# FFN 0's down products: one fp32 product replaced by three fp32r products on split factors

**Trace summary.** How to read it: one execution, slowest core, us unless ns; L and a number is a source line. 1 busy time by engine, 2 the same in 40 slices (tenths; PEclk the granted TensorE clock), 3 DMA queues, 4 the chain that set the end, 5 groups by cost and what they waited for, 6 DMA issues and landing times.

```text
span 736.4 us, 14082 instructions
## 1 busy us (share of the span) xinstructions
PE 666.6 (91%) x5245; PEld 345.0 (47%) x5245; DVE 532.2 (72%) x949; ACT 405.2 (55%) x571; POOL 406.5 (55%) x597
## 2 busy tenths in 40 slices
PE   4498999999887998999999989999999998898997
PEld 2133333433323466766655643333333333365897
DVE  4787888988897684853555558889988978666554
ACT  2047777777666644323222247677677756744443
POOL 5544557667411155778844573756965734447444
PEclk9559999999998899999999999999999989999999
DMA  5827644533500264585753405346438660004411
GB/s 146 208 88 175 201 130 110 140 93 66 134 2 6 77 173 119 108 190 148 168 143 84 85 1 135 91 126 169 134 107 201 140 189 2 25 25 130 119 33 37
DMA packets 61943, 82.06 MB, mean 111 GB/s; under 512 B 6560, under 2 KB 46000, under 8 KB 59728
## 3 DMA queue, kind: packets, MB, share of 16 engines
q1 hardware_dynamic: 59840, 77.34, 41.2%
q0 software_dynamic: 1760, 3.62, 1.5%
q10 hardware_dynamic: 276, 0.21, 0.1%
HBM read 57.83 MB, written 25.80 MB: 114 GB/s over the span
## 4 chain that ended last, share of the span: by engine, by line
PE 67%; ACT 12%; DVE 9%; issue 4%; DMA 4%; SPq 2%; POOL 2%; DVEq 0%; ACTq 0%; POOLq 0%
PE pair L474 11%; ACT prob L877 10%; PE outs L596 7%; PE misc L487 6%; PE pair L348 6%; PE pair L442 6%; PE outs L487 5%; PE pair L350 5%; PE pair L349 5%; PE outs L380 3%; PE misc L392 3%; DVE negmax L1162 2%; PE misc L498 1%; PE outs L693 1%; PE pair L733 1%
## 5 line engine op out<-in xcount | busy, mean ns | idle before, releaser
L1162 DVE TENSOR_REDUCE negmax<-pair 128x2 f32<-128x1024 f32 x256 | 307.0, 1212 | 52.1 <-PE pair L442 49.2
L877 ACT ACTIVATE prob<-pair 128x1024 f32<-128x1024 f32 x256 | 260.9, 1024 | 107.4 <-PE pair L474 105.8
L474 PE MATMUL pair<-qstack,kstack 54*128 54x256 bf16 x1024 | 103.5, 281 | 21.9 <-ACT prob L877 21.6
L442 PE MATMUL pair<-kstack,qstack 51*128 51x512 bf16 (+1 forms) x512 | 103.7, 402 | 15.2 <-DVE negmax L1162 7.0
L1396 DVE TENSOR_TENSOR hid<-pair,silu 128x512 f32<-128x512 f32 x68 | 46.6, 687 | 71.4 <-PE pair L350 60.0
L474 PEld LDWEIGHTS pair<-qstack,kstack 54*128 54x128 bf16 x1024 | 30.2, 95 | 132.7 <-ACT prob L877 101.6
L1012 ACT ACTIVATE silu<-pair 128x512 f32<-128x512 f32 x68 | 40.6, 598 | 88.7 <-PE pair L350 88.4
L487 PE MATMUL misc<-prob,vaug 128*32 128x256 f32 x1024 | 84.1, 404 | 1.9 <-DVE x L1190 1.7
L487 PE MATMUL outs<-prob,vaug 128*32 128x256 f32 x1024 | 85.5, 399 | 0.0
L348 PE MATMUL pair<-xT,eh 128*128 128x512 f32 x136 | 71.1, 523 | 0.0
L596 PE MATMUL outs<-hid,down 128*128 128x512 f32 x136 | 69.5, 593 | 0.7 <-POOL hid L1811 0.7
(11 more groups left out here) (286 smaller groups left out, 1122.8 us busy)
## 6 DMA issues: line engine op xcount, KB each, us to landing
kstack<-k_terms SPq DMA_DIRECT2D x30, 384.0 KB
w_here<-w_rows SPq DMA_DIRECT2D x32, 256.0 KB, 4.8
w_there<-w_rows SPq DMA_DIRECT2D x32, 256.0 KB, 4.8
k_terms<-kparts SPq DMA_DIRECT2D x16, 384.0 KB, 2.6
qstack<-q_terms SPq DMA_DIRECT2D x30, 192.0 KB, 3.2
ctx_nat<-in_ctxT SPq DMA_DIRECT2D x16, 256.0 KB, 3.4
k_terms<-kparts SPq DMA_DIRECT2D x16, 256.0 KB, 3.0
w_nat<-in_L_gu SPq DMA_DIRECT2D x3, 1056.0 KB, 6.1
```

The costliest lines, as they stand in the source:

```text
L442: return nc.tensor.matmul(to, qstack[n % 3][rows, g, qt * P:(qt + 1) * P], kstack[n % 3][rows, g, :], start=True, stop=True)
L474: e = nc.tensor.matmul(bank[m + r][:, k * SQ:(k + 1) * SQ], kstack[n % 3][rows, g, (c + k) * P:(c + k + 1) * P], qstack[n % 3][rows, g, :] ...
L877: nc.scalar.activation(prob[:, quad % 2, 2 * g:2 * g + 2, c:c + 2, :].rearrange("p j c q -> p j (c q)"), pair[t_pair(n, step)][:, :, :], A ...
L1162: nc.vector.tensor_reduce(negmax[:, n % 2, 2 * g:2 * g + 2, qt], pair[score_pair(n, step)][:, :, :], AX.X, ALU.max, negate=True).then_inc( ...
```

**Starting point.**

| what | value |
|---|---|
| median time | 735.75 us |
| profiled execution, its own time | 737.72 us |
| its span | 736.4 us |
| PE / DVE / ACT / POOL busy | 666.6 / 532.2 / 405.2 / 406.5 us |
| PE share of the chain that ended last | 67% |
| down products (PE, L596), first to last start | 260.2 to 434.1 us |
| granted TensorE clock over the run | 0.962 |

**Reference program.**

```python
def _mlp(x, wg, wu, wd):
    return einsum('...i,hi->...h', silu(einsum('...h,ih->...i', x, wg)) * einsum('...h,ih->...i', x, wu), wd)
...
g = jnp.einsum('th,eih->eti', x, expert_gate)
u = jnp.einsum('th,eih->eti', x, expert_up)
outs = jnp.einsum('eti,ehi->eth', jax.nn.silu(g) * u, expert_down)
gathered = jnp.take_along_axis(jnp.transpose(outs, (1, 0, 2)), topk_idx[:, :, None], axis=1)
final = (gathered * topk_w[:, :, None]).sum(1)
shared = _mlp(residuals, shared_gate, shared_up, shared_down)
return final.reshape(orig_shape) + shared
```

**Modification.** The down weights and the middle values become two fp32r parts each. `down_hi` (in three tiles) and `down_lo` are made by GpSimd during attention 0, a copy and a subtraction for each of the 17 units. In FFN 0 ScalarE copies the weighted middle values of the unit before to `hid_hi` after each silu, and VectorE subtracts that from `hid0` into `hid_lo` after each product with silu. The down product becomes three fp32r products, and it runs three units behind. The work that stands beside the units moves by one unit from unit 21 on.

```diff
-LAG = 2
+LAG = 3
...
             def down_0(m):
                 blk, place, u = unit_of(m)
-                if u == EP:
-                    pe.wait_ge(u_mul, m + 1)
-                else:
-                    pe.wait_ge(w_mul, weighted(m + 1))
+                hi, lo = hid_hi[:, m % 4, :], hid_lo[:, m % 4, :]
+                pe.wait_ge(h_lo, m + 1)
                 if place == 0:
                     bank_free(SUM)
-                nc.tensor.matmul(bank[SUM], down0[:, u, :], hid0[:, m % 4, :], start=place == 0, stop=place == EP).then_inc(d_done, 1)
+                nc.tensor.matmul(bank[SUM], down_high(u), hi, start=place == 0, stop=False)
+                nc.tensor.matmul(bank[SUM], down_high(u), lo, start=False, stop=False)
+                nc.tensor.matmul(bank[SUM], down_lo[:, u, :], hi, start=False, stop=place == EP).then_inc(d_done, 1)
...
                     nc.scalar.activation(silu0[:, m % 2, :], bank[m % 2], ACT.Silu).then_inc(silu_done, 1)
+                    if m > 0:
+                        high_hidden(m - 1)
+                high_hidden(NB * UNITS - 1)
...
+            def high_hidden(m):
+
+                if unit_of(m)[2] == EP:
+                    act.wait_ge(u_mul, m + 1)
+                else:
+                    act.wait_ge(w_mul, weighted(m + 1))
+                act.wait_ge(d_done, m - 3)
+                nc.scalar.activation(hid_hi[:, m % 4, :], hid0[:, m % 4, :], ACT.Copy).then_inc(h_hi, 1)
...
+            def low_hidden(m):
+
+                ve.wait_ge(h_hi, m + 1)
+                nc.vector.tensor_tensor(hid_lo[:, m % 4, :], hid0[:, m % 4, :], hid_hi[:, m % 4, :].bitcast(FP32), ALU.subtract).then_inc(h_lo, 1)
...
                     nc.vector.tensor_tensor(hid0[:, m % 4, :], bank[2 + m % 2], silu0[:, m % 2, :], ALU.mult).then_inc(u_mul, 1)
+                    if m > 0:
+                        low_hidden(m - 1)
                     if 37 <= m and m % 2:
                         maximum(B, (m - 37) // 2)
+                low_hidden(NB * UNITS - 1)
...
+            def split_weights(hi, lo, whole):
+
+                count["split"] += 1
+                nc.gpsimd.tensor_copy(hi, whole).then_inc(w_high, 1)
+                pool.wait_ge(w_high, count["split"])
+                nc.gpsimd.tensor_tensor(lo, whole, hi.bitcast(FP32), ALU.subtract).then_inc(w_low, 1)
...
+            def split_down(u):
+                pool.wait_ge(ld_down, 16)
+                split_weights(down_high(u), down_lo[:, u, :], down0[:, u, :])
...
+                    if layer == 0 and b >= 2 and step == 12:
+                        for u in range(3 * (b - 2), min(3 * (b - 1), EP + 1)):
+                            split_down(u)
```

More of the change, by code:

```diff
@@ L74 @@
 FFN_0, FFN_1 = 48, 208
+SPLIT_0 = 2 * (EP + 1)
 SHARED_EARLY = 5
@@ L189, in build @@
         down0 = sbuf("down0", [P, EP + 1, D], FP32, wscope)
+        wscope.close()
+        sbuf("e_lo_again", [P, EP + 1, 2, D], F32R, wscope)
+        down_lo = sbuf("down_lo", [P, EP + 1, D], F32R, wscope)
         route = sbuf("route", [P, 6, BT, E0], FP32, wscope)
@@ L193, in build @@
         yT0 = sbuf("yT0", [P, 1, BLK], FP32, wscope)
+        down_hi = [sbuf("down_hi0", [P, 8, D], F32R, wscope)]
         wscope.close()
@@ L213, in build @@
         slots(qstack, "qstack", SQ, [1, 2])
-        w_here = sbuf("w_here", [P, 5, BLK], FP32)
+        w_here = sbuf("w_here", [P, 4, BLK], FP32)
+        down_hi.append(sbuf("down_hi1", [P, 4, D], F32R))
         sort = ExitStack()
@@ L232, in build @@
         eh = sbuf("eh", [P, EP + 1, 2, D], F32R)
+        down_hi.append(sbuf("down_hi2", [P, EP + 1 - 12, D], F32R))
         scope = ExitStack()
@@ L255, in build @@
         hid0 = sbuf("hid0", [P, 4, BLK], FP32, ffn0)
+        hid_hi = sbuf("hid_hi", [P, 4, BLK], F32R, ffn0)
+        ffn0.close()
+        sbuf("w_there_again", [P, 2 * GROUP + 2, BLK], FP32, ffn0)
+        hid_lo = sbuf("hid_lo", [P, 4, BLK], F32R, ffn0)
         ffn0.close()
@@ L322, in build @@
         y_copied, y_high = sem("y_copied"), sem("y_high")
-        rt_hi, rt_lo, e_hi, e_low = sem("rt_hi"), sem("rt_lo"), sem("e_hi"), sem("e_low")
+        rt_hi, rt_lo, w_high, w_low = sem("rt_hi"), sem("rt_lo"), sem("w_high"), sem("w_low")
+        h_hi, h_lo = sem("h_hi"), sem("h_lo")
         logits_done, scored, routed, weights_set, w_turned, w_copied = (
@@ L329, in build @@
         sum_copied, sum_turned, sum_added = sem("sum_copied"), sem("sum_turned"), sem("sum_added")
-        gu_hi, gu_lo, gu_high, gu_low = sem("gu_hi"), sem("gu_lo"), sem("gu_high"), sem("gu_low")
+        gu_hi, gu_lo = sem("gu_hi"), sem("gu_lo")
         sg_done, su_done, ssilu_done, su_mul, sd_done = sem("sg_done"), sem("su_done"), sem("ssilu_done"), sem("su_mul"), sem("sd_done")
@@ L344, in weight_buffer, with down_high @@
             return (w_here, w_there)[i // 2][:, GROUP * (i % 2):GROUP * (i % 2 + 1), :]
+        def down_high(u):
+            i = 0 if u < 8 else 1 if u < 12 else 2
+            return down_hi[i][:, u - (0, 8, 12)[i], :]
         def three_products(to, w, v):
@@ L608, in ffn_0 @@
             def ffn_0():
-                pe.wait_ge(e_low, EP + 1)
-                pe.wait_ge(ld_down, 16)
+                pe.wait_ge(w_low, SPLIT_0)
                 for m in range(NB * UNITS):
@@ L647, in ffn_0 @@
                         v_project(B + 1, M)
-                    if m == 24:
+                    if m == 25:
                         x_turn(B)
-                    if m == 25:
+                    if m == 26:
                         q_project(B)
-                    if m in (27, 28):
-                        k_project(B + 1, M, m - 27)
+                    if m in (28, 29):
+                        k_project(B + 1, M, m - 28)
                     if m in (46, 47):
                         k_project(B + 2, M, m - 46)
-                    if m == 30:
+                    if m == 31:
                         x_turn(B + 1)
-                    if m == 31:
+                    if m == 32:
                         q_project(B + 1)
@@ L674, in shared_unit @@
                 xs = xT[:, 0, cols], xT[:, 1, cols]
-                pe.wait_ge(gu_low, 1)
+                pe.wait_ge(w_low, SPLIT_0 + 1)
                 pe.wait_ge(xT_lo, B + 2 * blk + 2)
@@ L798, in ffn_1 @@
                 finish_1(NB - 1)
-                pe.wait_ge(gu_low, len(GU_EARLY))
+                pe.wait_ge(w_low, SPLIT_0 + len(GU_EARLY))
                 pe.wait_ge(gu_lo, len(GU_LATE))
@@ L997, in ffn_0 @@
                         copy_weights(3, SIDE)
-                    if m == 25:
+                    if m == 26:
                         copy_x(B)
-                    if m in (28, 29):
-                        copy_k(B + 1, M, m - 28)
+                    if m in (29, 30):
+                        copy_k(B + 1, M, m - 29)
                     if m in (47, 48):
                         copy_k(B + 2, M, m - 47)
-                    if m == 31:
+                    if m == 32:
                         copy_x(B + 1)
@@ L1370, in ffn_0 @@
                         set_bias(1)
-                    if m == 21:
+                    if m == 22:
                         x_statistics(B)
-                    if m == 23:
+                    if m == 24:
                         ve.wait_ge(x_rstd, 2 * (B + 1))
                         normalise(B, 0, x_normed_first)
-                    if m == 25:
+                    if m == 26:
                         x_statistics(B + 1)
-                    if m == 26:
+                    if m == 27:
                         rope_q(B)
-                    if m == 28:
+                    if m == 29:
                         ve.wait_ge(x_rstd, 2 * (B + 2))
                         normalise(B + 1, 0, x_normed)
-                    if m == 32:
+                    if m == 33:
                         rope_q(B + 1)
@@ L1718, in parts_of_q @@
                     nc.gpsimd.tensor_tensor(qparts[:, 2, :], left, qparts[:, 1, :], ALU.subtract).then_inc(q_lo, 1)
+            count = {"split": 0}
+            def split_weights(hi, lo, whole):
[3 more added lines that the diff above has]
+                nc.gpsimd.tensor_tensor(lo, whole, hi.bitcast(FP32), ALU.subtract).then_inc(w_low, 1)
             def split_experts(u):
                 pool.wait_ge(ld_ffn, FFN_0)
-                nc.gpsimd.tensor_copy(eh[:, u, :, :], e_nat[:, u, :, :]).then_inc(e_hi, 1)
-                pool.wait_ge(e_hi, u + 1)
-                nc.gpsimd.tensor_tensor(e_lo[:, u, :, :], e_nat[:, u, :, :], eh[:, u, :, :].bitcast(FP32), ALU.subtract).then_inc(e_low, 1)
+                split_weights(eh[:, u, :, :], e_lo[:, u, :, :], e_nat[:, u, :, :])
+            def split_down(u):
+                pool.wait_ge(ld_down, 16)
+                split_weights(down_high(u), down_lo[:, u, :], down0[:, u, :])
             def split_max(n, half):
@@ L1823, in ffn_0 @@
                         parts_of_k(B, m - 15)
-                    if m == 21:
+                    if m == 22:
```

(33 more changed lines are left out.)

**Predicted.** TensorE bounds the kernel before the change; afterwards VectorE's subtractions and GpSimd's work, unable to overlap, were expected to. Start +3, middle +8 and end -2 us on 735.75 give 745 us, range 728 to 757.

**Outcome.** The kernel now needs 2.9% more time.

The changed kernel takes 758.37 us, the median of 10 runs (753.37 to 760.32); the kernel before took 735.83 us beside it. The ratio is 1.0294, with a 95% interval of 1.0262 to 1.0325: it is slower by 22 us.

What follows compares the result with a forecast made beforehand.

Steps and rivals of the forecast that it cites:

- Three fp32r products save 0.16 us a unit, 11 us in all, and TensorE alone would end at 725 us: In FFN 0, an fp32 down product costs about 0.85 us, three fp32r ones 0.69; 68 units save 11 us.
- VectorE's subtraction from SBUF does not run beside a GpSimd instruction: VectorE operations that only read and write SBUF don't run beside GpSimd; a held subtraction delays the next product with silu.
- The start of the stage 3 us longer: The stage's start, with the routing on VectorE, was taken as 3 us longer.
- The middle 8 us longer: The middle of the stage was taken as 8 us longer, with subtractions and GpSimd's work together filling the time.
- The end 2 us shorter because GpSimd has room: The stage's end, where GpSimd has room, was taken as 2 us shorter.
- The weights' splits beside attention 0 hide: The splits of the weights beside attention 0 are small and should hide.
- The sum of +9 us: Start 3 us longer, middle 8 us longer and end 2 us shorter, added to 735.75 us, give 745 us.

**Why the prediction was right in direction and too small.**

The main cause: VectorE's new subtraction reads both operands from SBUF, and it and GpSimd's weighting (the product of the middle values with the routing weights) hold each other off. With one operand of the subtraction taken from PSUM, and the PSUM bank given back after it, the kernel took 740.2 us in place of 758.4. In the changed kernel the 68 subtractions took 63.7 us, 17 us more than 68 of the 0.682 us that they take when not held, and the 64 weightings took 98.2 us against 82.6 before. So 33 us of holding on two engines brought 17 to 18 us of time.

The ratios of five kernels, each times 735.8 us, give the account. Three fp32r products in place of one fp32, with ScalarE's copy but no subtraction and the queries in time: -11 us (ratio 0.9852). The queries' stack late: +8 (0.9957, the same with the late stack). The subtraction's own 0.68 us in VectorE's program, with the waits that it brings: +8 (1.0061, with one operand in PSUM; the bank's later return is in it, and its share was not measured). Holding each other off: +17 (1.0294). These add up to 22 us; by the intervals of the ratios each is uncertain by 4 to 6 us.

Where the time lies shows in the profiled execution of each kernel, as us from the start of one unit's product with silu to that of another:

| kernel | units 0 to 15 | 15 to 48 | 48 to 67 |
|---|---|---|---|
| before | 40.63 | 84.51 | 48.69 |
| changed | 48.54 | 92.53 | 52.42 |
| changed, the stacked queries one unit earlier | 48.54 | 89.19 | 52.41 |
| changed, one operand of the subtraction in PSUM | 46.97 | 85.01 | 45.90 |
| changed, the subtraction reads weights in SBUF and waits for nobody | 49.17 | 91.79 | 46.81 |
| changed, no subtraction | 42.05 | 84.62 | 45.69 |
| changed, no subtraction, the stacked queries one unit earlier | 41.20 | 78.94 | 45.68 |

Point by point:

- **Three fp32r products save 0.16 us a unit, 11 us in all, and TensorE alone would end at 725 us: right.** Without the subtraction and with the stacked queries one unit earlier the kernel took 726.3 us. Products start 0.23 us apart as forecast.
- **VectorE's subtraction from SBUF does not run beside a GpSimd instruction: right, and it goes both ways.** The forecast read it off held VectorE instructions alone; in the changed kernel GpSimd is held as well, from 1.29 to 1.53 us in the mean. It also drew the rule too wide, for any instruction that reads and writes SBUF: with one operand in PSUM the subtraction still reads the other from SBUF and writes to SBUF, and none was held. The Trainium skill states it in "SBUF — State Buffer", section "Who interferes with whom": a VectorE instruction with two SBUF inputs contends with a GpSimd instruction that reads SBUF, and one with at most one SBUF input does not, outside the two-port modes. The traces agree: mean 0.937 us with two SBUF inputs, 0.682 with one. The Trainium skill says in the same section that the order of issue decides who blocks; here too the trace agrees, 1.60 against 1.29 us for GpSimd when VectorE was first, 1.63 against 0.67 for VectorE when GpSimd was first.
- **The start of the stage 3 us longer: mis-sized, it was 7.9.** In the first 15 units VectorE also routes tokens, and the subtraction stands in line with these steps. Most of the loss here is not the holding: with one operand in PSUM the stretch still took 46.97 us, without the subtraction 42.05. So some 5 us go with the subtraction's place in VectorE's program, its own time and the waits around it, and 1.6 with the holding. VectorE was busy for 39.3 of the 48.5 us, against 27.3 of 40.6 before, and TensorE's weight loads waited 5.8 us for its product with silu, which frees a bank. Which part of the 5 us is work and which is waiting no run separates. The holding also reached the routing, small steps that depend on each other: seven took over 1.0 us before, eleven in the changed kernel, six with the operand in PSUM. One of 64 columns, never over 0.225 us in the kernel before, took 1.30 us at worst. The chain of waits of the changed kernel in this stretch shows four such steps close together, behind a weighting and a subtraction that were held too:

```profile
294.11 1.68 POOL hid L1863
...
296.47 1.09 DVE hid_lo L1371
297.56 1.21 DVE small L1329
...
301.38 1.24 DVE small L1335
...
302.64 1.23 DVE small L1338
...
305.31 1.19 DVE small L1342
```

  TensorE was busy for 16 to 18 of each 20 us there, and its granted clock fell to 0.91 and 0.93 in the two later stretches. Over units 0 to 15 it is 0.96, and so it is without the subtraction, so the clock is not what sets the two apart:

```profile
260.00:280.00 20.00, 15.99 (x62) 10.56 (x61) 19.55 (x66) 7.33 (x14) 12.42 (x9) 1.00 0.53 145
280.00:300.00 20.00, 18.28 (x80) 13.85 (x81) 14.09 (x36) 12.40 (x21) 12.02 (x8) 0.91 0.39 109
300.00:320.00 20.00, 16.85 (x68) 11.90 (x68) 18.37 (x40) 8.27 (x16) 14.41 (x11) 0.93 0.29 70
```

  (Columns: stretch, length, then busy time and instructions of TensorE, its weight loads, VectorE, ScalarE, GpSimd; then granted clock, share and GB/s of DMA.)
- **The middle 8 us longer: the size held (8.0), its reason only in part, and so partly by luck.** 5.0 of the 8.0 us lie between units 36 and 37, where TensorE waited for the stacked queries. The forecast had no such term. The move by one unit put their write and their load in SyncE's program each behind one more load of routing weights that waits for GpSimd's weightings. It costs also without the subtraction, 7 us between the two kernels that differ in it alone; of that, 5.7 lie in the middle, and 3.3 in the changed kernel. The rest of the middle is the holding that was forecast, less TensorE's gain: with one operand in PSUM the middle was 7.5 us shorter, though TensorE still stood for the stacked queries.
- **The end 2 us shorter because GpSimd has room: wrong in sign, it was 3.7 us longer.** This is the step that failed: it left the holding out where GpSimd is idle for half of the time (11.6 of 22 us busy from 430 to 452). A low busy share does not keep the two apart. The subtraction waits for ScalarE's copy, and by then the next weighting has just started: over the last ten units it came some 0.20 us behind one in every second unit, took 1.63 us in place of 0.67, and delayed the maximum behind it, for which TensorE's next scores wait. Two units took 5.81 us there against 5.01. With one operand in PSUM, the same order and the same wait for the copy, they took 4.69, and the end was 2.8 us shorter than before. With both operands in SBUF but no wait for the copy the subtraction was first and was not held there, and two units took 4.69 as well. So it took the wait for the copy and the holding together to lengthen the end; with either gone it was shorter than before.
- **The weights' splits beside attention 0 hide: right.** FFN 0's first product with silu starts at 255.50 us, against 257.65 before.

So the gain of TensorE, the holding as the main cost and the direction were right. The sum of +9 us was less than half of the measured 22, and its range ended at 757, just under the median of 758.4: the holding was left out of the end, which so had the wrong sign, the start was too small, and TensorE's stop for the stacked queries had no term.

**What to carry to other kernels.**

Before putting a VectorE instruction with both operands in SBUF beside GpSimd's work, look at what it holds off in both directions and what stands behind it in each program. Here one operand in PSUM removed the holding altogether; no run here shows a kernel that does so with the right values. Lay out when the two start, not only how busy they are: waits in a fixed order can bring them together again and again, even where one is idle for half of the time. When work is moved by a step, look in every queue, that of the transfers too, at what it now stands behind.

**What the runs showed that was not expected.**

The stacked queries' load, issued 1.6 us later than in the kernel before (344.22 against 342.59) in the kernel without the subtraction, made TensorE stand 3.37 us and run on at the lower clock level, because its own work had also become faster and was ready for the scores at 346.8 instead of 351.2. One unit's place in SyncE's program was worth 7 us of 733. And a held instruction waits less than the full overlap suggests: the weighting that started at 424.42 ended 1.15 us after the subtraction before it (424.87), not 1.29 us after.
